# Cross-channel attention on one core: which batches VectorE turns, and the order and queues of the loads

### What does this kernel compute?

```python
B, C, N, H = (16, 128, 1024, 8)           # x and ctx: (16, 128, 1024) float32
rgb = jnp.transpose(rgb_emb, (0, 2, 1)); geo = jnp.transpose(geo_emb, (0, 2, 1))
scale = (C // H) ** (-0.5)
def heads(x, w):
    return (x @ w.T).reshape(b, n, H, d).transpose(0, 2, 1, 3)
def xca(q, k, v):
    attn = jax.nn.softmax(jnp.einsum('bhni,bhnj->bhij', q, k) * scale, axis=-1)
    out = jnp.einsum('bhnd,bhde->bhne', v, attn)
    return out.transpose(0, 2, 1, 3).reshape(b, n, c)
res_p2r = xca(heads(rgb, wq_rgb), heads(geo, wk_point), heads(geo, wv_point)) @ proj_p2r.T
res_r2p = xca(heads(geo, wq_point), heads(rgb, wk_rgb), heads(rgb, wv_rgb)) @ proj_r2p.T
return jnp.transpose(rgb + res_p2r, (0, 2, 1)) + jnp.transpose(geo + res_r2p, (0, 2, 1))
```

### What was edited?

The pairs turned by VectorE become (5,6), (8,9), (11,12), (14,15). The ctx loads of batch 0 are issued by ScalarE. The quarters of every pair are issued half by SyncE and half by ScalarE, those of x in one step and those of ctx in the next; the plain copy of a VectorE batch is issued later than that of a TensorE batch. The stores go out one step later, with five output slots. In TensorE's steps that turn a batch, the weight product (`uv_product`) of the first two steps comes behind the first half turn, the y product behind the first gram half, and the second half turn ahead of the t product; ScalarE's and VectorE's copies follow.

```diff
-OUT_SLOTS = 4
+OUT_SLOTS = 5
-VECTOR_PAIRS = ((4, 5), (7, 8), (10, 11), (13, 14))
+VECTOR_PAIRS = ((5, 6), (8, 9), (11, 12), (14, 15))
...
+        issued_in = {2 + 2 * pair if pair < PAIRS else VECTOR_PAIRS[pair - PAIRS][1] + 1: pair
+                     for pair in range(len(VECTOR_PAIRS))}
...
@@ SyncE
             sp.dma_start(x_raw[:, 0, first], x[0][:, first]).then_inc(x_first, 16)
-            sp.dma_start(g_raw[:, 0, first], ctx[0][:, first]).then_inc(g_first, 16)
             sp.dma_start(x_raw[:, 0, second], x[0][:, second]).then_inc(x_loaded[0], 16)
-            sp.dma_start(g_raw[:, 0, second], ctx[0][:, second]).then_inc(g_loaded[0], 16)
             load_plain(1)
...
             load_plain(3)
-            load_turned(sp, x_turn, xz, xz_loaded, 0, (0, 2, 1, 3))
-            load_turned(sp, g_turn, gz, gz_loaded, 0, (0, 2, 1, 3))
             load_plain(4)
-            load_turned(sp, x_turn, xz, xz_loaded, 1, (0, 1))
-            load_turned(sp, g_turn, gz, gz_loaded, 1, (0, 1))
-            load_plain(5)
-
-            for i in range(3, B + 3):
-                for pair in range(PAIRS, len(VECTOR_PAIRS)):
-                    if i == VECTOR_PAIRS[pair - PAIRS][1] + 1:
-                        pair_turned(sp, pair - PAIRS)
-                        load_turned(sp, x_turn, xz, xz_loaded, pair, (0, 1))
-                        load_turned(sp, g_turn, gz, gz_loaded, pair, (0, 1))
-                if i + 3 < B:
-                    sp.wait_ge(x_lo_ready, i - 2)
-                    sp.wait_ge(g_lo_ready, i - 2)
-                    load_plain(i + 3)
-                if i >= 4:
-                    store(i - 4)
+            for i in range(2, B + 4):
+                for b in range(5, B):
+                    if i == max(2, b - 1 if b in on_vector else b - 3):
+                        if b >= RAW_SLOTS:
+                            sp.wait_ge(x_lo_ready, b - RAW_SLOTS + 1)
+                            sp.wait_ge(g_lo_ready, b - RAW_SLOTS + 1)
+                        load_plain(b)
+                x_pair, g_pair = issued_in.get(i), issued_in.get(i - 1)
+                if x_pair is not None:
+                    if x_pair >= PAIRS:
+                        pair_turned(sp, x_pair - PAIRS)
+                    load_turned(sp, x_turn, xz, xz_loaded, x_pair, (0, 1))
+                if g_pair is not None:
+                    load_turned(sp, g_turn, gz, gz_loaded, g_pair, (0, 1))
+                if i >= 5:
+                    store(i - 5)
...
@@ TensorE (uv_product and y_product hold the lines that stood here)
-                if 0 <= s < B:
...
+                if 0 <= s < B and l >= 0:
+                    uv_product(s)
                 if i in on_tensor:
                     turn_half(i, 0)
+                if 0 <= s < B and l < 0:
+                    uv_product(s)
+                if 0 <= y < B and i not in on_tensor:
+                    y_product(y)
...
                     gram_half(g, 0)
+                if 0 <= y < B and i in on_tensor:
+                    y_product(y)
+                if i in on_tensor:
+                    turn_half(i, 1)
                 if 0 <= y < B:
                     pe.wait_ge(y_copied, y + 1)
...
-                if i in on_tensor:
-                    turn_half(i, 1)
                 if 0 <= g < B:
                     gram_half(g, 1)
...
@@ ScalarE
+            nc.scalar.dma_start(g_raw[:, 0, first], ctx[0][:, first]).then_inc(g_first, 16)
+            nc.scalar.dma_start(g_raw[:, 0, second], ctx[0][:, second]).then_inc(g_loaded[0], 16)
...
                     split_hi(s, x_raw, x_loaded, x_hi, x_hi_ready)
+                if x_pair is not None:
+                    if x_pair >= PAIRS:
+                        pair_turned(act, x_pair - PAIRS)
+                    load_turned(act, x_turn, xz, xz_loaded, x_pair, (2,))
+                if g_pair is not None:
+                    load_turned(act, g_turn, gz, gz_loaded, g_pair, (2,))
                 if l >= 0:
                     evacuate(l, 0)
...
                     split_hi(s, g_raw, g_loaded, g_hi, g_hi_ready)
+                if x_pair is not None:
+                    load_turned(act, x_turn, xz, xz_loaded, x_pair, (3,))
+                if g_pair is not None:
+                    load_turned(act, g_turn, gz, gz_loaded, g_pair, (3,))
+                if i in on_tensor:
+                    copy_xt(i, 1)
                 if 0 <= y < B:
                     act.wait_ge(t_summed, y + 1)
...
-                if i in on_tensor:
-                    copy_xt(i, 1)
...
@@ VectorE
                     turn_half(i, 1, xz, xz_loaded, xt, xt_turned)
+                if i in on_tensor:
+                    copy_gt(i, 0)
                 if small_on:
                     dve.wait_ge(y_done, y + 1)
...
-                if i in on_tensor:
-                    copy_gt(i, 0)
```

More of the change, by code:

```diff
@@ L167, in x_turned_half @@
                 eng.wait_ge(xt_copied, 2 * on_tensor.index(b) + 1 + half)
+        issued_in = {2 + 2 * pair if pair < PAIRS else VECTOR_PAIRS[pair - PAIRS][1] + 1: pair
+                     for pair in range(len(VECTOR_PAIRS))}
+        first, second = slice(0, HALF), slice(HALF, N)
         def plain_loaded(eng, b, loaded):
@@ L209, in store @@
                 sp.dma_start(out[b], out_sb[:, b % OUT_SLOTS, :]).then_inc(out_stored[b % OUT_SLOTS], 16)
-            first, second = slice(0, HALF), slice(HALF, N)
             sp.dma_start(x_raw[:, 0, first], x[0][:, first]).then_inc(x_first, 16)
-            sp.dma_start(g_raw[:, 0, first], ctx[0][:, first]).then_inc(g_first, 16)
             sp.dma_start(x_raw[:, 0, second], x[0][:, second]).then_inc(x_loaded[0], 16)
-            sp.dma_start(g_raw[:, 0, second], ctx[0][:, second]).then_inc(g_loaded[0], 16)
             load_plain(1)
@@ L302, in last_parts, with uv_product, y_product @@
                     last.then_inc(half_done, 1)
+            def uv_product(s):
+                pe.wait_ge(gram_lo_ready, s + 1)
+                if s == 0:
+                    pe.wait_ge(wu_lo_ready, 1)
+                else:
+                    pe.wait_ge(uv_copied, s)
+                nc.tensor.matmul(uv_ps, gram_hi[:, :], wu_hi[:, :, :], start=True, stop=False)
+                nc.tensor.matmul(uv_ps, gram_hi[:, :], wu_lo[:, :, :], start=False, stop=False)
+                nc.tensor.matmul(uv_ps, gram_lo[:, :], wu_hi[:, :, :], start=False, stop=True).then_inc(uv_done, 1)
+            def y_product(y):
+                if y >= 1:
+                    pe.wait_ge(y_copied, y)
+                pe.wait_ge(probs_ready, y + 1)
+                for a, wv in enumerate((WVP, WVR)):
+                    last = nc.tensor.matmul(y_ps[:, a * P:(a + 1) * P], probs[:, a, :], w_sb[:, wv, :],
+                                            start=True, stop=True)
+                last.then_inc(y_done, 1)
             pe.wait_ge(warm_ready, 1)
@@ L388, in copy_xt @@
                 nc.scalar.copy(xt[:, b % 2, half * HALF:(half + 1) * HALF], xt_ps[:, :]).then_inc(xt_copied, 1)
-            issued_in = {3 if pair < PAIRS else VECTOR_PAIRS[pair - PAIRS][1] + 1: pair
-                         for pair in range(1, len(VECTOR_PAIRS))}
+            nc.scalar.dma_start(g_raw[:, 0, first], ctx[0][:, first]).then_inc(g_first, 16)
+            nc.scalar.dma_start(g_raw[:, 0, second], ctx[0][:, second]).then_inc(g_loaded[0], 16)
             for i in range(B + 4):
                 s, y, l = i - 2, i - 3, i - 4
-                pair = issued_in.get(i)
+                x_pair, g_pair = issued_in.get(i), issued_in.get(i - 1)
                 if 0 <= s < B:
@@ L411, in _ @@
                     split_hi(s, x_raw, x_loaded, x_hi, x_hi_ready)
[L412 to L415, removed]
+                if x_pair is not None:
[4 more added lines that the diff above has]
+                    load_turned(act, g_turn, gz, gz_loaded, g_pair, (2,))
                 if l >= 0:
                     evacuate(l, 0)
-                if pair is not None:
-                    load_turned(act, g_turn, gz, gz_loaded, pair, (2,))
                 if l >= 0 and l not in (B - 3, B - 2):
@@ L428, in _ @@
                     copy_xt(i, 0)
-                if pair is not None:
-                    load_turned(act, x_turn, xz, xz_loaded, pair, (3,))
                 if 0 <= s < B:
                     split_hi(s, g_raw, g_loaded, g_hi, g_hi_ready)
+                if x_pair is not None:
[4 more added lines that the diff above has]
+                    copy_xt(i, 1)
                 if 0 <= y < B:
@@ L439, in _ @@
                     evacuate(l, 1)
-                if i in on_tensor:
-                    copy_xt(i, 1)
-                if pair is not None:
-                    load_turned(act, g_turn, gz, gz_loaded, pair, (3,))
                 if i == 1:
```

### What did one profiled run look like?

How to read it: one execution, slowest core, us unless ns; L and a number is a source line. 1 busy time by engine, 2 the same in 40 slices (tenths; PEclk the granted TensorE clock), 3 DMA queues, 4 the chain that set the end, 5 groups by cost and what they waited for, 6 DMA issues and landing times.

```text
span 137.9 us, 2676 instructions
## 1 busy us (share of the span) xinstructions
PE 123.4 (90%) x858; PEld 111.4 (81%) x858; DVE 71.3 (52%) x210; ACT 86.1 (62%) x194; POOL 77.2 (56%) x41
## 2 busy tenths in 40 slices
PE   7959879969992599999999999999999999979790
PEld 7838879868982598989898989898989898958560
DVE  0124255757750058696358696258696255353310
ACT  3133867765873427786967786967785967785341
POOL 5000668593756320959581959581959581959000
PEclk9999999999999689999999999999999999999999
DMA  4799999999999999999999999999603030300334
GB/s 138 250 373 417 283 226 232 227 277 288 259 349 378 367 349 322 249 209 312 421 374 341 316 206 353 412 411 415 247 12 152 5 152 0 157 0 0 152 155 152
DMA packets 16349, 34.25 MB, mean 248 GB/s; under 512 B 1360, under 2 KB 9680, under 8 KB 16336
## 3 DMA queue, kind: packets, MB, share of 16 engines
q1 hardware_dynamic: 13072, 30.94, 70.6%
q10 hardware_dynamic: 3264, 3.15, 8.2%
HBM read 25.69 MB, written 8.39 MB: 247 GB/s over the span
## 4 chain that ended last, share of the span: by engine, by line
PE 69%; DMA 17%; ACT 3%; DVE 2%; SPq 2%; issue 2%; POOL 2%; ACTq 0%; DVEq 0%
PE out_ps L299 24%; PE gram_bank L279 19%; DMA g_raw<-in_ctx_dram 17%; PE sy_bank L332 5%; PE gt_ps L258 5%; PE xt_ps L258 4%; PE t_bank L343 3%; PE sy_bank L359 2%; PE t_bank L344 2%; PE sy_bank L358 2%; ACT expd L407 2%; POOL x_lo L194 2%; PE uv_bank L322 1%; PE uv_bank L324 1%; PE uv_bank L323 1%
## 5 line engine op out<-in xcount | busy, mean ns | idle before, releaser
L194 POOL TENSOR_TENSOR x_lo<-x_raw,x_hi 128x1024 fp32r<-128x1024 f32 x16 | 38.0, 2374 | 45.0 <-ACT x_hi L375 45.0
L197 POOL TENSOR_TENSOR g_lo<-g_raw,g_hi 128x1024 fp32r<-128x1024 f32 x16 | 37.9, 2371 | 4.6 <-ACT g_hi L375 4.6
L279 PE MATMUL gram_bank<-gt,xt 128*128 128x128 f32 x256 | 34.4, 278 | 0.0
L279 PEld LDWEIGHTS gram_bank<-gt,xt 128*128 128x128 f32 x256 | 31.8, 195 | 0.0
L382 ACT COPY out_sb<-out_ps 128x512 f32<-128x512 f32 x32 | 18.6, 580 | 4.6 <-PE out_ps L299 3.1
L465 DVE COPY gt<-gt_ps 128x512 f32<-128x512 f32 x16 | 11.0, 688 | 14.6 <-PE gt_ps L258 14.6
L509 DVE COPY y_sb<-sy_bank 128x256 f32<-128x256 f32 x16 | 6.7, 421 | 22.8 <-PE sy_bank L332 22.8
L437 ACT CAST t_hi<-t_bank 128x256 fp32r<-128x256 f32 x16 | 6.0, 372 | 20.0 <-DVE t_bank L516 20.0
L407 ACT ACTIVATE expd<-scores,min_neg 128x128 f32<-128x128 f32 x32 | 12.6, 396 | 8.6 <-DVE min_neg L478 8.6
L375 ACT CAST g_hi<-g_raw 128x1024 fp32r<-128x1024 f32 x16 | 16.9, 1055 | 0.0
L375 ACT CAST x_hi<-x_raw 128x1024 fp32r<-128x1024 f32 x16 | 16.6, 1036 | 0.0
(11 more groups left out here) (49 smaller groups left out, 205.8 us busy)
## 6 DMA issues: line engine op xcount, KB each, us to landing
x_raw<-in_x_dram SPq DMA_DIRECT2D x15, 512.0 KB, 14.4
g_raw<-in_ctx_dram SPq DMA_DIRECT2D x15, 512.0 KB, 14.9
out_dram<-out_sb SPq DMA_DIRECT2D x15, 512.0 KB, 13.4
xz<-in_x_dram SPq DMA_DIRECT2D x10, 256.0 KB, 12.4
gz<-in_ctx_dram SPq DMA_DIRECT2D x10, 256.0 KB, 13.3
xz<-in_x_dram ACTq DMA_DIRECT2D x6, 256.0 KB, 15.5
gz<-in_ctx_dram ACTq DMA_DIRECT2D x6, 256.0 KB, 13.4
x_raw<-in_x_dram SPq DMA_DIRECT2D x2, 256.0 KB, 3.8
```

Source lines behind the costliest of these rows:

```text
L194: nc.gpsimd.tensor_tensor(x_lo[:, slot, :], x_raw[:, raw_slot, :], x_hi[:, slot, :].bitcast(F32), ALU.subtract).then_inc(x_lo_ready, 1)
L197: nc.gpsimd.tensor_tensor(g_lo[:, slot, :], g_raw[:, raw_slot, :], g_hi[:, slot, :].bitcast(F32), ALU.subtract).then_inc(g_lo_ready, 1)
L279: last = nc.tensor.matmul(gram_ps, xt[:, b % 2, cols], gt[:, b % 2, cols], start=(t == 0), stop=(t == TILES - 1))
```

### How fast was the old version?

| | |
|---|---|
| time, median of 3 | 139.81 us |
| profiled execution, its own time | 139.92 us |
| its span in the trace | 137.9 us |
| TensorE (PE) busy | 123.4 us, 90% |
| VectorE (DVE) busy | 71.3 us, 52% |
| ScalarE (ACT) busy | 86.1 us, 62% |
| GpSimd (POOL) busy | 77.2 us, 56% |
| DMA | 34.25 MB, mean 248 GB/s |
| TensorE busy 80 to 95 us | 15.00 of 15.00 us |
| DMA share 80 to 95 us, 95 to 110 us | 1.03, 0.34 |

### Faster or slower?

The edit saved 6.2% of the run time.

The changed kernel took 130.76 us (median of four runs, 130.61 to 130.88) against 139.78 us for the kernel before on the same chip (median of four, 138.76 to 141.02): ratio 0.938, 95% interval 0.933 to 0.943. Ratios compare only the runs of each kernel within 1.5% of its fastest.

A forecast was written before the change was run, and what follows sets the result against it. The prediction took TensorE as busy without a break from about 50 to 120 us, with gains only before. Its terms, 5.3 + 1.5 + 0.5 + 1.1 - 2.5 = 5.9 us, turned 139.8 into 133.9 us, range 131.2 to 137.3.

The forecast's parts named there:

- all that can be won lies before 50 us: From about 50 to 120 us TensorE is busy without a break and keeps the same work, so gains lie earlier.
- the hole at step 6: TensorE's waits for batch 6's plain x and ctx, then slowed work, expected gone: 2.46 + 1.42 + 1.4 = 5.3 us.
- filling the gap in steps 2 and 3: A turn fills the weight product's waits of 0.68 and 0.81 us for the gram's low part: 1.5 us won.
- ctx of batch 0 on ScalarE's queue: At the start, batch 1 is issued about 1 us earlier; counted as 0.5 us won.
- the wait of 1.1 us behind the first turned pair: TensorE's old loss of 1.07 us behind VectorE's late turned ctx was to go: 1.1 us won.
- a new wait of 2.5 us: First turned pair's last ctx quarter, issued near 22 us, lands at 37 us; step 5 wants VectorE's turns by about 34.4 us.

### Why was the prediction right in direction and missed the size?

The main cause of the gain is the order in which SyncE issues the plain copies: those of a batch that TensorE turns now leave ahead of the turned pair of the same step and ahead of copies that are not turned but only split into their high and low parts, some steps later. In the two traces this is 5.6 of the 9.1 us won: TensorE's step 6 took 13.66 us, with waits of 2.46 and 1.42 us for batch 6's plain copies, where the step without waits takes 8.03 us. With the order of the plain copies alone put into the kernel before, that step took 8.02 us, and the kernel took 132.74 us (132.55 to 138.35) where the kernel before took 138.17 us beside it (134.99 to 140.87). With the new pairs but the old order it took 141.28 us. With everything but the new pairs it took 131.66 us. The changed kernel took 130.76 us. What the fifth output slot, the later stores and the two queues for the quarters add was not measured alone.

Point by point:

- **That all that can be won lies before 50 us** was right. Behind step 7 the two traces run in parallel: 9.05 us apart at the start of that step, 9.1 us at the end.
- **That the hole at step 6 goes, 5.3 us,** was right in place and in mechanism and a little small: 5.6 us were there, as the slow stretch behind the two waits cost 1.75 us and not 1.4. The reason given was 2 MB less in front of the next TensorE batch, and the queue agrees: that batch's first plain copy left at 24.25 us in place of 29.82 us, with nothing left to issue in front of it, as SyncE had waited 8.2 us for GpSimd to free the slot. What it left out is that the order does this and the pairs do not: the old pairs with loads in order of use lose nothing at step 6. Nor did it see that the next turned pair sets the same trap. Moving batch 6's copies forward alone took 141.94 us, against 142.19 us for the kernel before beside it, since the same stall came back at batch 9, whose copies stood behind 11.8 us of issuing a pair.
- **That filling the gap in steps 2 and 3 brings 1.5 us** was somewhat large: 1.0 us by the traces, as TensorE now waits for ScalarE's copy of the turned x in part of the gap. With the old order inside the steps the kernel took 131.97 us, 1.2 us more.
- **That ctx of batch 0 on ScalarE's queue brings 0.5 us** was small: the turn of batch 1 began 1.07 us earlier, all of what the earlier issue gave. With these loads back on SyncE the kernel took 132.08 us, 1.3 us more. The forecast had the loads leave about 1 us earlier and counted half of it, with no row behind the half.
- **That the wait of 1.1 us behind the first turned pair goes** was right: 1.3 us by the length of the step (7.61 in place of 6.28 us).
- **That a new wait of 2.5 us comes for the first turned pair is the step that failed.** It took the last quarter of ctx to leave near 22 us, to land 15.0 us later at 37 us, and to be wanted by 34.4 us. It left at 18.76 us, took 12.7 us, and was there at 31.5 us; VectorE came to it at 33.02 us without waiting. The issue was misplaced most, by 3.2 us; the landing time was 2.3 us too long. In the source the issue stands behind ScalarE's cast of ctx (g_hi), a place reached near 22 us in the kernel before (that cast starts at 21.67 us); in the trace after it left while ScalarE was still casting x, ahead of that cast. The whole schedule also stood 1 to 2 us earlier by then. The mechanism itself is real: with that one quarter issued a step later (27.14 us) VectorE waited 7.53 us, TensorE 6.72 us, and the kernel took 139.62 us. The margin in the changed kernel is 1.5 us.

The issue in ScalarE's timeline of the changed kernel, the landing time (the last number of the second view), and VectorE's first turn of that ctx, without a wait:

```profile
18.34 1.03 ACT L389 CAST x_hi<-x_raw 128x1024 fp32r<-128x1024 f32 x1
18.76 0.32 ACTq L154 DMA_DIRECT2D gz<-in_ctx_dram  x1
...
20.02 1.05 ACT L389 CAST g_hi<-g_raw 128x1024 fp32r<-128x1024 f32 x1
```

```profile
gz<-in_ctx_dram ACTq DMA_DIRECT2D x1, 256.0 KB, 12.7
```

```profile
33.02 0.70 DVE L471 STREAM_TRANSPOSE gt<-gz 128x512 f32<-128x512 f32 x1
```

By the traces the terms are 5.6 + 1.0 + 1.1 + 1.3 - 0 = 9.0 us, against 5.3 + 1.5 + 0.5 + 1.1 - 2.5 = 5.9 us forecast. The cost that never came is 2.5 us of the difference. The four gains were off by only 0.6 us together, in part by luck: singly they missed by between 0.5 us too much and 0.6 us too little, and these errors cancel in part.

The Trainium skill bears on this in its page "DMA: Bandwidth & Descriptors". Under "Issuing engines are not separate DMA queues" it states that transfers of all issuing engines run on the same 16 DMA engines, so that issuing from several saves only the sequencer's time, which it calls usually small beside the transfer. The first half agrees with this case: after the change SyncE's queue took 70.9% and ScalarE's 14.2% of the same 16 engines' span, the bytes are the same, and the slices of the DMA row stay at 9 for as long as loads run. The time at the sequencer is not small here: a single issue held SyncE for 5.56 us, and with the plain copies alone put in the order of use the median was 5.4 us lower. Of the clock: with the new pairs and the old order TensorE waited 6.60 and 1.91 us and ran at a granted 0.50 between these waits, the lower of its two levels; the changed kernel, with no wait above 0.6 us on a transfer, shows no dip. The Trainium skill, "TensorE: Matmul & The Clock Gate", under the HAM clock gate, states that an idle TensorE is put to half its clock, 1.2 in place of 2.4 GHz; the traces agree.

### What carries over to other kernels?

Order the loads of an in-order queue by the step in which the first engine reads them, for the whole run and not only where the stall shows: removing one stall lets the next batch run into the same arrangement three steps on. Before crediting a stall to bandwidth, look in the issuing engine's queue for what it issued in front of the late load, how long it stood there, and when that was first wanted. When a moved load is the risk, take its issue time from the queue rows of the trace, not from where the instruction stands in the source, and its need from the in-order engine that reads it, and price both.

### What did the runs show of the hardware?

- An issue on SyncE took 0.38 to 0.5 us at the start and 0.33 us after it had issued nothing for 8 us. While loads ran without a gap it took up to 5.56 us for a single one in the kernel before, 7.34 us with the new pairs and the old order, and 11.8 to 12.8 us for the four quarters of a pair with batch 6's copies moved forward in the kernel before. Whatever stands behind it in that queue waits, stores too: in the changed kernel the copy of batch 0's output was done by 26.5 us, but its store left at 32.84 us, behind the issue of two quarters that took 5.76 us.
- An issue on ScalarE's queue left ahead of a cast that stands in front of it in the source (18.76 us against 20.02 us).
- A load takes mostly 10 to 20 us to land in this kernel while transfers run without a gap (10.3 and 12.5 us for batch 7 after, 15.6 and 17.5 us for batch 4 with the new pairs and the old order). One of 256 KB is little faster than one of 512 KB: on the page of the kernel after, the medians of the four groups of quarters are 10.8 to 14.6 us, those of the plain copies 14.6 and 15.1 us.
- A stall costs TensorE more than its length: after 6.72 us of standing (the ctx quarter issued a step later), the granted clock from 42 to 49 us was 0.62, and the eight products of a gram half took 1.92 us in place of 1.06 us. The kernel before, which has such a stall, varied from 134.99 to 144.81 us over all calls, the changed one by 0.3 us in four runs; that the stall makes the variation was not tested.
